# A fused adapter, attention and mixture-of-experts kernel: loads and conditioning steps of the opening reordered, weight splits, residual sums and value copies moved

## The edit

The opening's loads get semaphores of their own: tokens and columns come first, then chunk 0's features and the down projection on one queue, and domains, matrices and the adapter's weights on ScalarE's queue; half of chunk 0's chosen expert matrices are issued by each of the two. Chunk 0's adapter, its norms and the scaling by the timestep come ahead of the style steps; the style's products stand between the parts of the query and key projections, and chunk 1's down projection and experts stand around chunk 0's scores. The four weight splits of chunk 0 have other places on ScalarE and VectorE. In all chunks ScalarE copies both halves of the values and copies the attention's residual out of PSUM (`take_x2`), and the output bias is added when `x1` is copied to `x1_kept`, so VectorE has neither. Chunk 1's adapter uses banks 6 and 7 instead of 2 and 3.

```diff
-ADAPTER_BANKS = ((2, 3, 2), (2, 3, 2), (7, 6, 6), (7, 6, 6))
+ADAPTER_BANKS = ((2, 3, 2), (6, 7, 6), (7, 6, 6), (7, 6, 6))
...
-        early = [
-            (ints, t["ints"]), (cols, t["cols"]), (domains, t["domains"]), (mats, t["mats"]),
-            (down_w, t["down_w"].rearrange("(k p) a -> p k a", p=P)),
-        ]
-        cond = [
-            (up_w, t["up_w"]), (norm0, t["norm0"].broadcast_to([P, 2, D])), (subj_emb, t["subj_emb"]),
-            (hyp_w1, t["hyp_w1"]), (sty_w2, t["sty_w2"]), (w_ada, t["w_ada"].rearrange("(k p) n -> p k n", p=P)),
-        ]
+        first = [(ints, t["ints"]), (cols, t["cols"])]
+        early = [(domains, t["domains"]), (mats, t["mats"])]
+        of_adapter = [(up_w, t["up_w"]), (norm0, t["norm0"].broadcast_to([P, 2, D]))]
+        of_style = [(subj_emb, t["subj_emb"]), (hyp_w1, t["hyp_w1"]), (sty_w2, t["sty_w2"])]
         main = [
-            (w_qkv, t["w_qkv"].rearrange("(k p) n -> p k n", p=P)), (wo, t["wo"].rearrange("(k p) n -> p k n", p=P)),
-            (biases, t["biases"].broadcast_to([P, 2, D])), (w1, t["w1"].rearrange("(k p) n -> p k n", p=P)),
+            (wo, t["wo"].rearrange("(k p) n -> p k n", p=P)),
+            (b2, t["b2"].broadcast_to([P, D])), (w1, t["w1"].rearrange("(k p) n -> p k n", p=P)),
             (w2, t["w2"].rearrange("(k p) n -> p k n", p=P)),
             (router, t["router"].rearrange("(k p) n -> p k n", p=P)), (moe_b2, t["moe_b2"]),
         ]
-        N_EARLY, N_COND, N_MAIN = 16 * len(early), 16 * len(cond), 16 * len(main)
-
-        def of_batches(v):
-
-            return v.rearrange("p (i s j d) -> p i s j d", i=2, s=2, d=HD)
+        N_FIRST, N_EARLY, N_MAIN = 16 * len(first), 16 * len(early), 16 * len(main)
+        N_ADAPTER, N_STYLE = 16 * len(of_adapter), 16 * len(of_style)
...
-            for dst, src in early:
-                sp.dma_start(dst[:], src).then_inc(early_in, 16)
+            for dst, src in first:
+                sp.dma_start(dst[:], src).then_inc(first_in, 16)
...
-            load_x(0)
-            load_x(1)
+            load_features(0)
+            sp.dma_start(down_w[:], t["down_w"].rearrange("(k p) a -> p k a", p=P)).then_inc(down_in, 16)
+            load_experts(0, CB // 2)
+            load_tokens(0)
+            load_features(1)
+            load_experts(1)
             load_part(0, 0)
+            load_tokens(1)
             store_part(0, 0)
...
             def values(c):
 
-                act.wait_ge(v_done.sem, v_done.of(c, 1))
-                for b2 in range(2):
-                    for s in range(2):
-                        act.activation(v_bd[64 * s:64 * s + 64, b2:4:2, :, s, :],
-                                       of_batches(bank[0][64 * b2:64 * b2 + 64, :])[:, :, s], ACT.Copy
-                                       ).then_inc(v0_ready.sem, 1)
+                for half, ready in enumerate((v0_ready, v1_ready)):
+                    act.wait_ge(v_done.sem, v_done.of(c, half + 1))
+                    for b2 in range(2):
+                        of_batch = bank[half][64 * b2:64 * b2 + 64, :].rearrange("p (i s j d) -> p i s j d", i=2, s=2, d=HD)
+                        for s in range(2):
+                            act.activation(v_bd[64 * s:64 * s + 64, 4 * half + b2:4 * half + 4:2, :, s, :], of_batch[:, :, s],
+                                           ACT.Copy).then_inc(ready.sem, 1)
 
             def keep(c):
 
                 act.wait_ge(x1_ready.sem, x1_ready.of(c, 2))
                 act.wait_ge(wo_done.sem, wo_done.of(c, 0))
-                act.activation(x1_kept[:], x1[:], ACT.Copy).then_inc(kept_ready.sem, 1)
+                for k in range(KD):
+                    ins = act.activation(x1_kept[:, k, :], x1[:, k, :], ACT.Identity, bias=bo[:, k:k + 1])
+                ins.then_inc(kept_ready.sem, 1)
+
+            def take_x2(c):
+
+                for g in range(2):
+                    act.wait_ge(wo_done.sem, wo_done.of(c, g + 1))
+                    act.activation(x2[:, 2 * g:2 * g + 2, :], bank[6 + g][:].rearrange("p (n d) -> p n d", d=D),
+                                   ACT.Copy).then_inc(x2_ready.sem, 1)
...
-            for dst, src in cond:
-                act.dma_start(dst[:], src).then_inc(cond_in, 16)
-            for dst, src in main:
-                act.dma_start(dst[:], src).then_inc(main_in, 16)
+            for dst, src in early:
+                act.dma_start(dst[:], src).then_inc(early_in, 16)
+            for dst, src in of_adapter:
+                act.dma_start(dst[:], src).then_inc(adapter_in, 16)
...
+            act.wait_ge(dom_ready, 1)
+            _, chosen = nc.values_load_multi_w_load_instructions(
+                dom_at[0:1, CB // 2:CB], engines=[mybir.EngineType.Activation], min_val=0, max_val=NDOM - 1)
+            for b in range(CB // 2):
+                act.dma_start(w_raw[:, CB // 2 + b, :],
+                              t["exp_w"][bass.ds(chosen[b], 1), :, :].rearrange("e a o -> a (e o)")
+                              ).then_inc(w_raw_in.sem, 16)
+            act.dma_start(w_ada[:], t["w_ada"].rearrange("(k p) n -> p k n", p=P)).then_inc(ada_in, 16)
+            for dst, src in of_style:
+                act.dma_start(dst[:], src).then_inc(style_in, 16)
 
             hidden(0)
...
+            act.dma_start(w_qkv[:], t["w_qkv"].rearrange("(k p) n -> p k n", p=P)).then_inc(qkv_in, 16)
+            for dst, src in main:
+                act.dma_start(dst[:], src).then_inc(main_in, 16)
+
+            act.wait_ge(mask_ready, 1)
+            for u in range(2):
+                mask(0, u)
+            split_high(0, 0)
+            queries(0)
+            keys(0)
+            split_high(0, 1)
+            values(0)
+            hidden(1)
             act.wait_ge(setup, SETUP_ABS)
             act.activation(soft[:, 1], soft[:, 0], ACT.Exp).then_inc(setup_act, 1)
             act.wait_ge(setup, SETUP_ABS + 1)
             act.activation(soft[:, 3], soft[:, 2], ACT.Ln).then_inc(setup_act, 1)
-            act.wait_ge(mask_ready, 1)
-            for u in range(2):
-                mask(0, u)
-            act.wait_ge(main_in, N_MAIN)
-            split_high(0, 0)
-            queries(0)
-            keys(0)
-            values(0)
             keep(0)
-            split_high(0, 1)
+            split_high(0, 2)
             exponentials(0, 0)
-            hidden(1)
             exponentials(0, 1)
-            split_high(0, 2)
             context(0, 0)
+            context(0, 1)
             mask(1, 0)
-            context(0, 1)
+            take_x2(0)
             mask(1, 1)
-            split_high(0, 3)
             queries(1)
             keys(1)
             keep(1)
 
             hidden(2)
             values(1)
+            split_high(0, 3)
...
-                    for u in range(2):
-                        mask(c + 2, u)
+                    mask(c + 2, 0)
+                take_x2(c + 1)
+                if c + 2 < NCH:
+                    mask(c + 2, 1)
                 split_high(c + 1, 2)
...
-            dve.memset(v_bd[:], 0.0).then_inc(zeroed, 1)
             dve.memset(hid2[A:A + 1, :], 1.0).then_inc(zeroed, 1)
             dve.memset(ones[:], 1.0).then_inc(zeroed, 1)
             dve.memset(picks[:, TT, :], 0.0).then_inc(zeroed, 1)
             dve.memset(empty[:].bitcast(U32), 0).then_inc(zeroed, 1)
-            dve.wait_ge(zeroed, 5)
+            dve.wait_ge(zeroed, 4)
             dve.memset(empty[:, D:D + 1].bitcast(U32), NO_TOKEN).then_inc(zeroed, 1)
-            dve.wait_ge(early_in, N_EARLY)
-            dve.tensor_copy(ident16[:], ident[:]).then_inc(zeroed, 1)
-            dve.tensor_copy(lower16[:], lower[:]).then_inc(zeroed, 1)
+            dve.wait_ge(first_in, N_FIRST)
...
-            dve.wait_ge(setup_pe, 1)
-            step(dve.tensor_copy(add_o[:], bank[7][0:A, 0:B]))
             assert done[0] == SETUP_DOM
...
-                def values():
-
-                    dve.wait_ge(v_done.sem, v_done.of(c, 2))
-                    for b2 in range(2):
-                        for s in range(2):
-                            dve.tensor_copy(v_bd[64 * s:64 * s + 64, 4 + b2:8:2, :, s, :],
-                                            of_batches(bank[1][64 * b2:64 * b2 + 64, :])[:, :, s]
-                                            ).then_inc(v1_ready.sem, 1)
...
-                def residual():
-                    for g in range(2):
-                        dve.wait_ge(wo_done.sem, wo_done.of(c, g + 1))
-                        dve.tensor_tensor(x2[:, 2 * g:2 * g + 2, :], bank[6 + g][:].rearrange("p (n d) -> p n d", d=D),
-                                          bo[:].unsqueeze(1).broadcast_to([P, 2, D]), ALU.add).then_inc(x2_ready.sem, 1)
...
             assert done[0] == SETUP_ANGLES
-            dve.wait_ge(cond_in, N_COND)
+            dve.memset(v_bd[:], 0.0).then_inc(zeroed, 1)
+            step(dve.tensor_scalar(bq4[:], bq[:], 0.25, None, ALU.mult))
```

(180 more changed lines are left out.)

## The program it belongs to

```python
# 1. adapter: down to 64, an expert matrix chosen by the domain of the sequence, up to 256, layer norm
hidden = gelu(x @ down_W.T + down_b)
hidden = where(valid, einsum('bsa,boa->bso', hidden, expert_W[idx]) + expert_b[idx], hidden) + domain_emb[idx]
x = layer_norm(hidden @ up_W.T + up_b + x) * gamma + beta
# 2. attention with 16 heads of 16, conditioned on a timestep
scale, shift = split(silu(sin_emb(timestep)) @ W_ada + b_ada)
x = ln(x) * (1 + scale) + shift
q, k, v = x @ Wq + bq, x @ Wk + bk, x @ Wv + bv
probs = softmax(where(mask, -inf, q @ k.T / 4 + attention_bias))
x = x + ((probs @ v) @ Wo + bo)
x = x + gelu2((ln(x) * g2 + beta2) @ W1 + b1) @ W2 + b2
# 3. a rotation of pairs of columns by two angles of each sequence
# 4. layer norm, instance norm with a style of the subject, top 2 of 8 experts
h = instance_norm(layer_norm(x)) * softplus(sty_gamma(subject)) + sty_beta(subject)
gates, idx = top_k(softmax(h @ router_w), 2)
out = x + sum over the two experts of gate * (relu(h @ exp_w1 + exp_b1) @ exp_w2 + exp_b2)
```

## Where the time went without the edit

| | |
|---|---|
| median of three runs | 686.25 us (685.91 to 686.96) |
| the profiled execution | 689.78 us, span 687.9 us |
| granted TensorE clock, mean | 0.93 |
| busy share of the span | PE 81%, VectorE 68%, ScalarE 43%, GpSimd 33% |
| chain that ended last, by engine | PE 53%, VectorE 24%, issue 7%, ScalarE 5%, DMA 5% |

### Profiler output for the unedited kernel

How to read it: one execution, slowest core, us unless ns; L and a number is a source line. 1 busy time by engine, 2 the same in 40 slices (tenths; PEclk the granted TensorE clock), 3 DMA queues, 4 the chain that set the end, 5 groups by cost and what they waited for, 6 DMA issues and landing times.

```text
span 687.9 us, 15375 instructions
## 1 busy us (share of the span) xinstructions
PE 557.8 (81%) x4840; PEld 413.9 (60%) x4841; DVE 468.5 (68%) x1308; ACT 297.2 (43%) x616; POOL 226.5 (33%) x137
## 2 busy tenths in 40 slices
PE   3719576999597997769949399999789999999992
PEld 1616355558385484654838248676567778777771
DVE  5573796689979979883897935886454646474751
ACT  1615542642564425535243232666364444353540
POOL 0412553207714238133370422122612313122222
PEclk9999668999988999989978599999999999999996
DMA  8583451913066451466606576773532322222220
GB/s 288 127 203 124 156 158 56 226 32 123 1 170 160 131 184 63 130 149 227 200 1 244 210 253 232 274 260 49 171 48 41 50 40 42 33 48 38 43 42 0
DMA packets 41176, 86.49 MB, mean 126 GB/s; under 512 B 7321, under 2 KB 31810, under 8 KB 37026
## 3 DMA queue, kind: packets, MB, share of 16 engines
q1 hardware_dynamic: 21744, 56.77, 24.1%
q0 software_dynamic: 8352, 16.99, 13.4%
q10 hardware_dynamic: 11026, 12.02, 5.9%
HBM read 57.23 MB, written 29.44 MB: 126 GB/s over the span
## 4 chain that ended last, share of the span: by engine, by line
PE 53%; DVE 24%; issue 7%; ACT 5%; DMA 5%; ACTq 3%; POOL 2%; SPq 0%; DVEq 0%; POOLq 0%
PE bank L1918 8%; PE bank L1743 6%; PE bank L1907 5%; PE bank L1909 5%; PE bank L1908 4%; PE bank L1919 4%; PE bank L1642 3%; PE bank L1707 2%; PE bank L1723 2%; DMA stage<-in_moe_w 2%; PE bank L1752 2%; PE bank L1697 2%; ACTq L855 2%; DVE stats L1038 2%; DVE sc_sum L1127 2%
## 5 line engine op out<-in xcount | busy, mean ns | idle before, releaser
L1907 PE MATMUL bank<-xs_f,w_moe 128*128 128x128 f16 x624 | 123.3, 221 | 11.0 <-issue 6.6
L1909 PE MATMUL bank<-xs_f,w_moe 128*128 128x128 f16 x624 | 123.6, 221 | 2.7 <-issue 2.7
L867 ACT ACTIVATE stage<-bank,cols 128x128 f32<-128x128 f32 x312 | 88.3, 373 | 81.7 <-PE bank L1909 39.3
L1908 PE MATMUL bank<-xs_f,w_moe 128*128 128x128 f16 x624 | 122.8, 220 | 0.7 <-issue 0.7
L646 POOL DMA_INDIRECT out_x<-x_kept,ids x39 | 62.6, 1606 | 171.3 <-DVE x_kept L1511 122.3
L1907 PEld LDWEIGHTS bank<-xs_f,w_moe 128*128 x624 | 61.1, 98 | 47.0 <-issue 19.2
L1918 PE MATMUL bank<-w_moe,split 128*128 x208 | 79.3, 384 | 0.6
L1908 PEld LDWEIGHTS bank<-xs_f,w_moe 128*128 x624 | 61.4, 98 | 3.6 <-issue 0.8
L1909 PEld LDWEIGHTS bank<-xs_f,w_moe 128*128 x624 | 61.2, 98 | 3.5 <-issue 2.5
L1743 PE MATMUL bank<-w_moe 128*128 128x512 f32 x128 | 59.6, 627 | 3.2 <-ACT w_moe L745 3.2
L1005 DVE SCALAR_TENSOR_TENSOR split<-stage,split 128x2048 f16<-128x2048 f32 x16 | 41.4, 2585 | 30.4 <-ACT split L685 30.4
(11 more groups left out here) (273 smaller groups left out, 1186.8 us busy)
## 6 DMA issues: line engine op xcount, KB each, us to landing
stage<-in_moe_w SPq DMA_DIRECT2D x16, 1024.0 KB, 7.7
w_split<-split SPq DMA_DIRECT2D x16, 1024.0 KB, 4.9
w_moe<-w_split SPq DMA_DIRECT2D x8, 2048.0 KB
w_moe<-in_bias POOLq DMA_DIRECT2D x8, 1024.0 KB, 11.6
xs<-dispatched ACTq DMA_DIRECT2D x41, 130.0 KB
w_moe<-in_x_f SPq DMA_DIRECT2D x4, 512.0 KB, 7.1
w_moe<-in_x_t SPq DMA_DIRECT2D x4, 512.0 KB, 8.0
out_x<-x4b ACTq DMA_DIRECT2D x4, 512.0 KB
```

The costliest lines, as they stand in the source:

```text
L867: ins = act.activation(h32[j][:, f, :], bank[banks + g][:, P * (f % 4):P * (f % 4) + P], ACT.Relu, bias=moe_b1[:, bass.ds(e, 1), f], scale ...
L1907: pe.matmul(o, hi, xs_f[j][:, k, :], start=(k == 0), stop=False)
L1908: pe.matmul(o, hi, xs_f[j][:, KD + k, :], start=False, stop=False)
L1909: mm = pe.matmul(o, lo, xs_f[j][:, k, :], start=False, stop=(k == KD - 1))
```

## A guess before measuring

It took a thin chain of waits to bound the opening and a VectorE busy 18.71 of 20 us the loop. Gains of 8 us at the context, 2 for the split and 4 in the loop gave 673 us, range 663 to 682.

## Measured

The edit saved 1.6% of the run time.

| | before | changed | ratio, 95% interval |
|---|---|---|---|
| first measurement | 686.40 us | 675.43 us | 0.9841 [0.9823, 0.9858] |
| measured again, with an experiment beside it | 686.52 us | 673.26 us | 0.9823 [0.9797, 0.9848] |

The change makes the kernel 11 to 13 us faster. The ratio is not the quotient of the two medians, which would be 0.981 in the second row. The profiled execution of after spans 673.5 us (675.41 us). That of before, 689.78 us, lies 3.4 us above its median, so a comparison of the two spans (14.4 us) overstates the gain: from the last chunk's feed-forward to the end it takes 294.1 us, where the other traces of this study have 291.0 to 292.4.

A forecast was written before the change was run, and what follows sets the result against it.

The forecast's parts named there:

- The opening's chain: Opening, before chunk 0's queries: adapter starts once its own loads are in, so queries start near 37.5 us, 13 us earlier.
- The domain term: VectorE's addition to chunk 0's expert sum: at about 15.5 us instead of 28.82, after loads, down projection, Gelu and selection.
- The stretch from there to the queries: From the domain term's addition to chunk 0's queries: claimed to stay at 21.9 us.
- "Some is given back" between queries and scores: Chunk 0, TensorE: added style products and chunk 1's down projection take about 7 us, leaving 8 us gain at the context.
- 4 us from VectorE in the loop: Chunk loop: VectorE loses value copies and sums, 3 us a chunk; 4 us should reach the end.
- 2 us from the moved split: Ahead of chunk 0's second norm: a 2.5 us weight split leaves VectorE's work there; 2 us should reach the end.
- The risk named, loads that crowd and splits that lag: Part 1's split on ScalarE waits for a late 1 MB load; if later splits lag too, about 692 us; slower 0.08.
- The sum of 14 us: Whole kernel: predicted total gain, 8 us kept where chunk 0's context starts plus 6 us from VectorE's relief.

## Afterwards

### Why the prediction was right, and where its sum was wrong

The prediction said 673 us in a range of 663 to 682, and faster; the kernel took 675.4 us, and 673.3 us when measured again. The main cause is the one it named, the opening's order: chunk 0's adapter no longer waits for the style steps, and its queries start 10.5 us earlier (12 us in four other traces with this opening). With only the opening and the places of chunk 1's first steps and masks changed, and VectorE's work and the splits as before, the kernel took 676.2 us, 10.3 us less than before; that is most of the gain of 11 to 13 us.

- **The opening's chain: right, and its size nearly so.** The domain term was put at 15.5 us and came at 18.4 (16.6 to 17.1 in four other traces with this opening). The stretch from there to the queries was kept at 21.9 us and measured 40.2 - 18.4 = 21.8. So the queries start 10.5 us earlier, not 13 (11.8 to 12.2 in the other four). The term that was off is the load of the chosen expert matrices, which landed at 12.7 (11.1 in the second trace of the changed kernel), with 3.6 us from there to the end of GpSimd's selection and 2 us of expert products behind it.
- **What carries the opening.** With the new loads but the style steps back ahead of the adapter, the kernel took 681.7 us. All the rest of the change, the new loads among it, thus brings 4.9 us against the kernel before, and moving the style steps brings 6 to 8 more, of which up to 2 belong to a split that then runs beside GpSimd's shift.
- **"Some is given back" between queries and scores: mis-sized.** It was put at 7 us. From the queries to the values it takes 10.6 us instead of 9.7, and chunk 1's down projection and the style output take 2.9 us, 3.8 together. The down projection took 1.93 us, where before it took 3.67. The gain at the context is 10.6 us, not 8.
- **4 us from VectorE in the loop: wrong.** The step took a busy share of 18.71 us in 20 for a limit. From chunk 0's feed-forward to the last chunk's it takes 258.0 us before, 260.7 and 259.8 changed, and 258.2 in the kernel before with only VectorE's work moved to ScalarE. Nothing of 3 us a chunk reached the end; the changed kernel takes 2 to 3 us longer there than before, which no run explains. The freed time turned into waiting: the two views of VectorE's waits below, of before (140 to 345 us) and of the changed kernel (125 to 335) (us in total, times, longest), show longer waits for the split's high part and for the router's products.

```profile
DVE split L1005 <- ACT split L685: 16.2, 3, 9.5
DVE w_moe L1141 <- PE bank L1726: 4.3, 3, 1.9
...
DVE logit L1220 <- PE bank L1766: 2.0, 2, 1.0
```

```profile
DVE split L1024 <- ACT split L684: 19.6, 3, 12.9
DVE logit L1224 <- PE bank L1769: 9.7, 2, 5.3
```

VectorE had itself stood idle ahead of the residual sums (4.3 us in this part of before): they began when TensorE's output projection ended, so taking them from VectorE could not start anything there sooner. What sets the loop's pace in the chain of waits is in good part the one staging tile, unchanged: part 3's split, a new load of 7.04 us, the next split on ScalarE and VectorE, and only then the second half of the scores. This chain of the changed kernel:

```profile
308.06 1.91 ACT split L684
309.99 2.30 DVE split L1024
312.69 7.04 DMA stage<-in_moe_w
319.76 1.92 ACT split L684
321.74 2.53 issue
324.27 2.48 DVE w_moe L1130 x4
```

- **2 us from the moved split: there, for another reason, and not by itself.** The prediction counted the split's own 2.5 us on VectorE. What it missed is that GpSimd's passes take some 2 us longer when they run beside a split (5.60 and 3.62 us, 4.09 and 2.04). This was to be read in the trace of before. The changed kernel removes three such cases. The first, a softmax pass, stood on the chain of waits ahead of chunk 0's context. TensorE did not wait for the second, a probability pass: it ended at 95.9 us, and TensorE went without a pause to the products behind it at 96.5. The third, chunk 1's pair of shifts, shortens TensorE's wait ahead of chunk 1's queries from 4.67 to 2.61 us.
- **A term at nothing: ScalarE's masks for chunk 1.** From chunk 0's context to chunk 1's queries the gain grows from 10.6 to 16.5 us, by more than the shifts' 2. Before, ScalarE wrote a mask for chunk 1 between the two halves of chunk 0's context, ahead of copies that TensorE's next products need; the change puts the mask behind both halves, and the prediction did not count that. The timelines of ScalarE and TensorE, before, and of TensorE, changed:

```profile
97.38 2.18 ACT L726 ACTIVATE w_moe<-mask_add 128x512 f32<-128x512 f32 x4
100.10 1.60 PE L1697 MATMUL bank<-mats,w_moe 128*128 128x128 f32 x8 [2.46 <-ACT w_moe L735]
101.63 4.26 PE L1707 MATMUL bank<-w_moe 128*32 128x64 f32 x64
```

```profile
87.19 1.15 PE L1700 MATMUL bank<-mats,w_moe 128*128 128x128 f32 x8 [0.25 <-ACT w_moe L744]
88.27 3.18 PE L1710 MATMUL bank<-w_moe 128*32 128x64 f32 x64
```

TensorE's wait falls from 2.46 to 0.25 us. The products behind it take 4.3 instead of 5.9 us, at a granted clock of 1.00 instead of 0.71. The kernel with only the opening and the places of chunk 1's first steps and masks changed has the short wait too (0.25 us), but its products take 5.9 us at 0.71, so the clock is not the masks' doing. No run moves these masks alone. About 2 us of the gain at chunk 1's queries are lost again by chunk 0's feed-forward, which waits 1.9 us for ScalarE, as that now has four more value copies and the split of part 3 right ahead of it.
- **The parts don't add.** With the splits' new places but VectorE's work back the kernel took 672.4 us; with VectorE's work moved but the splits at their old places 672.7; with neither 676.2; with both 673.3. So either of the two brings 3.5 to 3.8 us to the new opening, uncertain by some 2 us as these were not all measured together, and the second brings nothing measurable. The traces agree in direction: from chunk 0's queries to its feed-forward it takes 87.0 us with neither and 79.4 and 82.0 with one. Both cure the same place: with either, chunk 1's pair of shifts takes 2.04 or 2.09 us instead of 4.09. The wait of 1.9 us for ScalarE ahead of chunk 0's feed-forward stands in both traces of the whole change and in none of the two with one part put back; that it is what eats the second gain is too small for the times to show.
- **The risk named, loads that crowd and splits that lag: it did not come.** Part 1's high half was split at 52.3 us (64.9 before), ahead of the values' copies. ScalarE hardly waited for its load: it had finished the keys' copies at 52.1, and the load landed at 52.2. The split's own 1.9 us do stand on the chain of waits there.

The sum of 14 us thus had a right main term and errors that partly offset: more came in chunk 0 than was counted, and the loop gave nothing. That the forecast lies within 2.4 us of both measurements is in part luck.

### What to carry to other kernels

Before crediting time saved on a busy engine, look at what ended the wait ahead of each removed instruction; an engine with a 90% share in a loop may still be paced by a transfer that waits for a single buffer. Order an opening by the first use of each load, and put conditioning work that is needed late between long products of another engine. When two passes are laid side by side on GpSimd and VectorE, compare the duration of each with its shortest instance in the same trace.

### What the runs showed of the hardware that was not expected

The lengthening of GpSimd's passes looks like waiting, not sharing. Before, the split began at 70.63 and lasted 2.28 us; the pass that began at 70.79 took 1.98 us more than its usual 3.62, and 2.12 us of the split were left when it began. It also goes the other way: in the changed kernel a small VectorE operation began at 75.37, 0.26 us behind a GpSimd pass, and took 3.52 us, until 0.08 us after the pass ended (VectorE's and GpSimd's timelines):

```profile
75.11 3.70 POOL L563 TENSOR_TENSOR w_moe<-w_moe,sc_inv 128x2048 f32<-128x2048 f32 x1 [0.16 <-DVE sc_inv L1138]
75.11 0.23 DVE L1365 TENSOR_TENSOR gamma<-soft,gamma 128x64 f32<-128x64 f32 x1
75.37 3.52 DVE L1366 SCALAR_TENSOR_TENSOR gamma<-sty,gamma 128x64 f32<-128x64 f32 x1
```

With the style steps first, where no GpSimd pass ran beside it, the same operation took 0.22 us. The Trainium skill, page "SBUF — State Buffer", section "Who interferes with whom", says that a VectorE instruction with two inputs in SBUF contends with a GpSimd instruction that reads SBUF, that the shared ports are an exclusive lock, and that the order of issue decides who blocks. The trace agrees, with 2.12 us left of the split against 1.98 us of delay, and 3.52 us against 0.22. The delayed VectorE operation stands ahead of the second softmax sum, so in the changed kernel this small step keeps that sum waiting until 79.42, though its exponentials were ready at 76.9.
